# The message pass of an MPNN layer: adding the edge rows in the product's PSUM bank and joining the gathered rows two tiles at a time

### What does this kernel compute?

```python
def _L1_gnn_ref(h, edge_indices, edge_attr, W1, b1, W2, b2, W_ih, b_ih, W_hh, b_hh):
    row, col = (edge_indices[0], edge_indices[1])
    edge_in = jnp.concatenate([h[row], h[col], edge_attr], axis=-1)
    msg = jax.nn.relu(edge_in @ W1.T + b1) @ W2.T + b2
    agg = jax.ops.segment_sum(msg, row, num_segments=h.shape[0])
    ...
```

### Which lines change?

The edge rows are now added onto the product in its PSUM bank: the message reads and writes the bank, and reads `edge`. The join takes two tiles, [128, 2, 256], straight from two neighbouring banks and adds them onto the gathered rows; there are four joins in a group where there were two. A bank is free for the next product when its join is done, where it was free after its message; the buffer of edge rows is free after its messages, where it was free after its join. VectorE's order in a pair of tiles is message, message, addition of the first tile, join, addition of the second tile; before it was message and addition for four tiles and then the join. The Relu still takes four tiles.

```diff
@@ sync: load(q)
                         if q.since(1):
-                            sp.wait_ge(joined, 2 * q.n - 1 + half)
+                            sp.wait_ge(messages, (q.n - 1) * G + (half + 1) * (G // 2))
@@ vector
                         dve.wait_ge(products, q.n * G + t + 1)
-                        v = edge[:, half, m, :]
-                        dve.tensor_tensor(v, v, S.ps[:, 2 + t % PB, 0:D], ALU.add).then_inc(messages, 1)
+                        v = S.ps[:, 2 + t % PB, 0:D]
+                        dve.tensor_tensor(v, v, edge[:, half, m, :], ALU.add).then_inc(messages, 1)
                     return stage
 
-                def join(half):
+                def join(m):
                     def stage(q):
-                        if half == 0:
+                        if m == 0:
                             dve.wait_ge(gathered[q.slot], rows_in(q))
-                        at = slice(half * (G // 2), (half + 1) * (G // 2))
-                        dve.wait_ge(messages, q.n * G + at.stop)
-                        v = rows[:, q.slot, at, 0:D]
-                        dve.tensor_tensor(v, v, edge[:, half], ALU.add).then_inc(joined, 1)
+                        dve.wait_ge(messages, q.n * G + 2 * m + 2)
+                        v, bank = rows[:, q.slot, 2 * m:2 * m + 2, 0:D], 2 + 2 * m % PB
+                        dve.tensor_tensor(v, v, S.ps[:, bank:bank + 2, 0:D], ALU.add).then_inc(joined, 1)
                     return stage
 
+                def add_up(t):
+                    return lambda q: accumulate(dve, S, q, ids, D + 1, 2, summed, added, [t])
+
                 pipeline(dve, (0, select), *(
-                    stage for half in range(2) for stage in (
-                        *(s for t in range(half * (G // 2), (half + 1) * (G // 2)) for s in (
-                            (2, message(t)),
-                            (3, lambda q, t=t: accumulate(dve, S, q, ids, D + 1, 2, summed, added, [t])))),
-                        (2, join(half)))), written_out=True)
+                    stage for m in range(G // 2) for stage in (
+                        (2, message(2 * m)), (2, message(2 * m + 1)), (3, add_up(2 * m)), (2, join(m)),
+                        (3, add_up(2 * m + 1)))), written_out=True)
@@ scalar: rectify(q)
-                        act.wait_ge(joined, 2 * q.n + half + 1)
+                        act.wait_ge(joined, (q.n * 2 + half + 1) * 2)
@@ tensor: product_of(t)
                         if q.tile_since(t, PB):
-                            pe.wait_ge(messages, q.n * G + t - PB + 1)
+                            pe.wait_ge(joined, q.n * (G // 2) + (t - PB) // 2 + 1)
```

### What does the profiler show before the change?

The page is one execution under the profiler, slowest core; times in us unless marked ns, Lnnn a source line. Parts: engine busy times, 40 slices in busy tenths (PEclk is TensorE's granted clock), DMA queues, the critical chain, the costliest instruction groups (busy, mean ns, idle before and its releaser), DMA issues. The chain is left out here.

```text
span 7787.0 us, 82677 instructions
## 1 busy us (share of the span) xinstructions
PE 4956.8 (64%) x21442; PEld 3437.3 (44%) x21443; DVE 3979.5 (51%) x11544; ACT 2331.2 (30%) x4547; POOL 3386.3 (43%) x3181
## 2 busy tenths in 40 slices
PE   1214966777772876676777477755996555555685
PEld 0103644555552555444554355543664223232374
DVE  8200025777777445677452577784435334343544
ACT  0002334554550112233212355543332121221122
POOL 4773014656662441777203455520004773677043
PEclk9999987888885888888885677777997777676687
DMA  2102432333332434555213222210002332333323
GB/s 43 32 21 69 137 109 83 93 94 94 95 96 65 133 112 63 158 164 164 72 39 86 74 70 70 71 32 18 13 8 73 93 90 59 93 92 92 103 79 103
DMA packets 377709, 633.66 MB, mean 81 GB/s; under 512 B 130352, under 2 KB 258451, under 8 KB 376033
## 3 DMA queue, kind: packets, MB, share of 16 engines
q0 software_dynamic: 146096, 360.51, 16.4%
q1 hardware_dynamic: 231005, 263.55, 12.9%
q10 hardware_dynamic: 308, 6.40, 0.3%
HBM read 474.19 MB, written 155.98 MB: 81 GB/s over the span
## 5 line engine op out<-in xcount | busy, mean ns | idle before, releaser
L784 POOL DMA_INDIRECT conv_rows<-rows_b,index x832 | 850.6, 1022 | 1234.4 <-SPq L2708 892.5
L816 DVE TENSOR_TENSOR acc<-acc,ps 125x257 f32 (+1 forms) x1664 | 701.6, 422 | 937.1 <-DMA acc<-slots,ffn_slot_of 352.7
L2754 PE MATMUL ps<-conv_rows,conv_weight_of 128*125 128x256 f32 x1664 | 630.7, 520 | 600.1 <-issue 294.8
L784 POOL DMA_INDIRECT gat_rows<-rows,index x416 | 480.9, 1156 | 887.1 <-POOLq L93 467.8
L2754 PEld LDWEIGHTS ps<-conv_rows,conv_weight_of 128*125 128x125 f32 x1664 | 366.6, 247 | 864.2 <-issue 550.6
L532 PE MATMUL ps<-front_L_gnn_W_t,front_attr_t 64*125 64x256 f32 x800 | 377.0, 648 | 415.1 <-issue 377.2
L784 POOL DMA_INDIRECT mpnn_rows<-rows_b,index x416 | 479.4, 1152 | 336.0 <-POOLq L1650 151.8
L333 POOL DMA_INDIRECT records_src<-by_src_edge_stage,by_src_edge_slot x400 | 425.6, 1064 | 441.4 <-DMA by_src_edge_stage<-edge_rows 175.3
L784 POOL DMA_INDIRECT hyp_rows<-rows,index x416 | 427.4, 1027 | 390.7 <-PE ps L2361 257.1
L1024 ACT CAST room<-ps 125x1024 bf16<-125x1024 f32 x416 | 408.7, 1014 | 508.4 <-remote 240.4
L2742 ACT ACTIVATE conv_weight_of<-conv_onehot_b,index 128x125 f32<-128x125 bf16 x832 | 251.5, 386 | 968.8 <-DVE conv_onehot_b L2726 780.9
(11 more groups left out here) (591 smaller groups left out, 10604.8 us busy)
## 6 DMA issues: line engine op xcount, KB each, us to landing
mpnn_edge<-records_src SPq DMA_DIRECT2D x104, 512.0 KB
edge_rows<-front_edge_ring SPq DMA_DIRECT2D x100, 451.5 KB
by_src_edge_stage<-edge_rows SPq DMA_DIRECT2D x100, 451.5 KB
conv_rows<-rows_b,index POOLq DMA_INDIRECT x832
front_attr<-in_edge_attr SPq DMA_DIRECT2D x100, 112.0 KB
rows_b<-acc SPq DMA_DIRECT2D x15, 560.0 KB
second_w<-in_L_ffn_w SPq DMA_DIRECT2D x1, 8192.0 KB
slots<-mlp_y SPq DMA_DIRECT2D x56, 128.0 KB
```

The source lines that it names most:

```text
L784: pool.indirect_dma_start(out=rows[:, n % U, t, :], out_offset=None, in_=table, in_offset=bass.IndirectOffsetOnAxis(ap=ends[:, n * G + t:n ...
L816: dve.tensor_tensor(here, here, S.ps[0:P, t % banks, 0:width], ALU.add).then_inc(added, 1)
L2754: pe.matmul(S.ps[0:P, t, 0:D], weight_of[:, q.slot, t, :], rows[:, q.slot, t, :], start=True, stop=True).then_inc(summed, 1)
```

### How long did it take before?

| what | value |
|---|---|
| time, median of 3 runs | 7793.76 us (7783.3 to 7818.37) |
| the profiled execution: its own time, span | 7789.0 us, 7787.0 us |
| VectorE's messages, first and last start | 3106.3 us, 3781.0 us |
| 3400 to 3500 us: busy PE, DVE, ACT, POOL | 71.54, 71.51, 29.11, 70.64 us |
| 3400 to 3500 us: granted TensorE clock | 0.85 |
| 3200 to 3700 us: ScalarE's Relu waits for the join | 300.4 us |
| 3200 to 3700 us: TensorE's sums wait for the Relu | 96.5 us |
| 3200 to 3700 us: VectorE's one-hots wait for ScalarE | 79.4 us |

### What happened to the run time?

Change in run time: +0.35%.

The changed kernel took 7828.7 us (median of 35 runs) beside 7802.18 us for the kernel before (35 runs): a ratio of 1.0035, 95% interval 1.0025 to 1.0046, so 0.35% slower and clear of noise, where 0.5% faster was forecast (7758 us, from 7722 to 7795).

A forecast was written before the change was run, and what follows sets the result against it. No single engine was taken to bound the stage, but a ring of waits through several. Tail 0.65 us, about 0.2 more in low-clock groups, less 0.15 added work: 0.7 us a group, 36 over 52, giving 7758 us (7722 to 7795).

The forecast's parts named there:

- a shorter tail: End of a step: last join shrinks from 1.22 to 0.68 us, wait for the last sum goes; 0.65 us a group gained.
- Sizes: VectorE's operations: messages keep their size, a join of 512 elements takes 683 ns, four take 2.73 us where two took 2.44.
- a bank held until its join: PSUM banks of the products: holding them should cost little, since TensorE needs a bank again only about three tiles later.
- More VectorE work: Joins on VectorE: 0.29 us a group of added work, of which 0.15 us was let come back as lost time.
- the ring: Last product, its message, an addition, second join, Relu, next step's first sum: claimed to set a group's 13.0 us.
- 0.2 more at the low clock: End of a step in low-clock groups: about 0.2 us more gained, as the wait for the last sum goes.
- The way to the other side: VectorE's ring already binds, longer joins show in full, products wait for banks: 0.5 us a group, 7820 us; slower 0.09.

### Why was the prediction wrong?

The main cause, as far as it is shown: TensorE's results come late, after its records say that the matmuls ended, and with the change VectorE waits 0.89 us more per group for such late results (2.50 in place of 1.61 us), 46 us over 52 groups. That is more than the 17 us saved ahead of the one-hots, and the kernel got 0.35% slower. What in the change makes the kernel slower is shown in part: the gain forecast from a shorter tail is worth nothing, and pairing the messages costs by itself. Why TensorE is late stays open. The prediction had no term for either.

- **Sizes: right.** A join of two tiles was estimated at 683 ns and took 681; a message took 426 ns in place of 415. Products waited only 2.7 us in the whole stage for a bank held until its join.
- **More VectorE work, 0.15 us a group of it showing: not seen.** The prediction let 0.15 us of the work of two more joins come back. VectorE was working 8.93 us of a group after, 8.95 before: the joins took 141.6 us of the stage in place of 126.8, but the messages covered 165.0 in place of 172.5, though each was longer, since two in a row overlap a little. With the messages and additions alternating again it was 9.31 us.
- **A shorter tail: there, but worth nothing.** The prediction said that a group's time is set by a ring (last product, its message, an addition, the last join, the Relu, the first sum of the next step), so that what is taken out of the ring comes off the group. From the start of the last message to that of the Relu the mean did fall, from 2.25 to 1.38 us, and the one-hots waited 1.60 us in place of 1.92. The prediction counted this in full, as 0.65 us a group and 0.2 more at the low clock. This step failed. With the last join moved ahead of the last addition and nothing else changed, the ratio was 0.9999 (0.9985 to 1.0013); with two of the three bf16 passes of each product left out, the same move made undisturbed steps 11.3 in place of 11.7 us, and the stage 34 us longer (23 us by the timed medians), since 9 of 44 steps took over 14.5 us where none did without the move. The reading that fits is that a step has a second limit, TensorE's late results: what the tail gives they take back, and more than that when products are light.
- **The paired order: not priced.** The prediction followed the ring through the last join only and left out what changes in the middle of the step: with both messages of a pair ahead of the first addition, the sum of an even tile waits for an addition that waits for the odd tile's product. The stretch from the first sum of a step to its last product grew from 7.73 to 8.84 us while the tail behind that product shrank from 3.60 to 2.99 us. Pairing the messages in the kernel before, and nothing else, gave the ratio 1.0021 (1.0000 to 1.0042), 16 us; undoing the pairing in the changed kernel brought its ratio from 1.0028 down to 1.0012 and the time from first to last message to 689.0 us, from 702.4 and 696.7.
- **The way to the other side** was told as longer joins that show in full and products that wait for their banks, 7820 us. The time was close to that, 7828.7 us, but by luck: the products hardly waited for banks, and VectorE's working time didn't grow.

How the loss divides: undoing the pairing returns 8 to 14 of the 22 to 28 us. What is left, 14 us in the stage and 9 us by the ratio 1.0012, can't be told from nothing by the timed runs (0.9989 to 1.0036). The kernel before with four joins of two tiles from SBUF in place of two, and the last join ahead of the last addition, had 1.0008 (0.9991 to 1.0024), so a cost of the four joins is possible but not shown, and none shows for the messages in PSUM. Open is what makes TensorE pause. It isn't the amount of its work alone: with one of three passes per product the kernel before waited 0.78 us a group for late results in place of 1.61, but the changed kernel still 2.07 us in place of 2.50. It isn't the fall of the granted clock itself, for the time at 1.2 GHz was 216 and 225 us and results were late before the clock fell. It isn't missing edge rows, for which VectorE waited under 4 us in the stage in either kernel. Transfers as such were not tested: in the pauses the DMA engines were busy for 0.76 and 0.72 of the time (before and after), against 0.51 and 0.49 outside them, but with one pass per product, in the kernel before, it was 0.50 against 0.60.

### What carries over to other kernels?

A ring of waits through several engines may stand beside another limit of almost the same length; before counting a shorter tail in full, ask what the middle of the step waits for, and compare the starts of consumers with the recorded ends of their matmuls: where they start 1 to 3 us late, TensorE's records don't tell when its results were there, and a gain elsewhere can vanish. When reordering an in-order engine that feeds another, write down for each item which result it now stands behind; here two messages in a row put the addition, and so the next sum, behind one more product. Look at the distribution of steps, not the mean: shorter typical steps with a few of 15 to 20 us among them, as here, say that something else than the part that was shortened limits them. And hold a stage's time in one profile against the timed median of its runs: two of the profiles here were of the slowest of ten.

### What did the runs show of the hardware?

- TensorE's matmuls are reported late in bursts while the clock records say full speed. In the kernel before, 79% of the 53 pauses, and in the changed one 88% of the 49, were within 0.06 us of a multiple of 0.715 us (0.7, 1.4, 2.1, 2.9 us), where chance would give 17%; all but one in each began in a stretch with the granted clock at 1.00 (2.4 GHz). With one pass per product this held for 54 of 115 pauses in the changed kernel and for 11 of 86 in the kernel before, so it is no general rule; a pause, as counted here, can also hold time in which TensorE had nothing to do. The Trainium skill's page "TensorE: Matmul & The Clock Gate", section "Seeing it yourself", warns that single clock events of a trace have been seen to be unreliable on trn2; these traces can't tell whether the clock or something else holds the results back.
- GpSimd's gathers became faster when the join took one operand from PSUM: 992 ns on average in place of 1152.

```profile
L784 POOL DMA_INDIRECT mpnn_rows<-rows_b,index x416 | 479.4, 1152 | 336.0 <-POOLq L1650 151.8 <-issue 117.2 <-PE ps L1834 43.2
...
L784 POOL DMA_INDIRECT mpnn_rows<-rows_b,index x416 | 412.8, 992 | 427.3 <-POOLq L1650 149.3 <-PE ps L1834 121.9 <-issue 118.0
```

  The first line is of the kernel before, the second of the changed one. It was worth nothing here, since GpSimd waits for free slots. The Trainium skill's page "SBUF — State Buffer", section "SBUF: two separate sides", says that a VectorE operation with two SBUF inputs takes a pair of ports that it shares with GpSimd, against a GpSimd operation that reads SBUF, for the whole instruction. The traces agree: in the kernel before, the 163 gathers that ran beside a join took 1253 ns on average and up to 2000, and in the changed one the 174 beside a join took 952 ns and at most 958, as long as a gather with neither a join nor a one-hot beside it in either kernel (953 ns). With joins of two tiles from SBUF the mean of all gathers was 1049 ns, so about two thirds of the gain came with shorter joins alone.
